# A one-core retention and mixture-of-experts layer: queries projected by feature with pair-swapped partners, keys and values in one product

**Profile.** How to read it: one execution, slowest core, us unless ns; L and a number is a source line. 1 busy time by engine, 2 the same in 40 slices (tenths; PEclk the granted TensorE clock), 3 DMA queues, 4 the chain that set the end, 5 groups by cost and what they waited for, 6 DMA issues and landing times.

```text
span 617.1 us, 23955 instructions
## 1 busy us (share of the span) xinstructions
PE 513.4 (83%) x8787; PEld 449.4 (73%) x8787; DVE 427.2 (69%) x1217; ACT 338.1 (55%) x932; POOL 332.9 (54%) x372
## 2 busy tenths in 40 slices
PE   4867998799999999988899999999999998885000
PEld 3755766577777777766799999999999998784000
DVE  6958789699999999999444444444444457553676
ACT  5753766467777777766455444445554455454221
POOL 7730078777777777750146666566666556433000
PEclk9995899889999999999899999999999999998555
DMA  8860003932222222223167777777777768883996
GB/s 237 266 89 18 12 20 119 248 114 79 70 71 70 70 81 72 71 78 135 59 226 254 252 250 244 246 257 257 255 250 255 249 228 288 291 293 120 309 291 210
DMA packets 85563, 108.02 MB, mean 175 GB/s; under 512 B 13430, under 2 KB 67969, under 8 KB 85392
## 3 DMA queue, kind: packets, MB, share of 16 engines
q1 hardware_dynamic: 72784, 86.41, 44.5%
q0 software_dynamic: 8416, 17.13, 8.5%
q10 hardware_dynamic: 4320, 3.93, 2.0%
HBM read 33.61 MB, written 23.32 MB: 92 GB/s over the span
## 4 chain that ended last, share of the span: by engine, by line
PE 50%; DVE 27%; issue 11%; DMA 6%; SPq 3%; ACT 2%; DVEq 1%; POOL 0%; ACTq 0%; POOLq 0%
PE bank L1174 19%; PE bank L1183 18%; DVE xall L783 9%; DMA work<-y_d 4%; DVE rstd L767 4%; DVE t L758 3%; DVE t L754 2%; PE bank L1164 2%; DVE sg L748 2%; PE bank L1043 1%; PE bank L995 1%; DVE bst L693 1%; PE bank L977 1%; PE bank L1059 1%; SPq L297 1%
## 5 line engine op out<-in xcount | busy, mean ns | idle before, releaser
L467 POOL DMA_INDIRECT y_d<-work,yi x135 | 131.8, 976 | 142.9 <-DVE work L906 112.5
L445 POOL DMA_INDIRECT xs_d<-work,posu x128 | 124.8, 975 | 39.4 <-issue 38.7
L1174 PE MATMUL bank<-work 128*128 128x256 f32 (+1 forms) x632 | 133.6, 355 | 8.1 <-issue 7.1
L1183 PE MATMUL bank<-work 128*128 128x128 f32 x1080 | 133.6, 275 | 0.4 <-DVE work L900 0.4
L1183 PEld LDWEIGHTS bank<-work 128*128 128x128 f32 x1080 | 126.8, 192 | 0.6 <-DVE work L900 0.6
L1174 PEld LDWEIGHTS bank<-work 128*128 128x128 f32 x632 | 104.7, 192 | 19.7 <-issue 8.9
L900 DVE TENSOR_TENSOR work<-bank,work 128x256 f32<-128x256 f32 (+1 forms) x79 | 30.5, 386 | 123.9 <-PE bank L1183 122.4
L640 ACT ACTIVATE work<-bank,work 128x256 f32<-128x256 f32 (+1 forms) x316 | 113.9, 450 | 0.1
L633 ACT ACTIVATE work<-bank 128x256 f32<-128x256 f32 (+1 forms) x79 | 27.8, 353 | 128.7 <-PE bank L1164 128.7
L783 DVE TENSOR_TENSOR xall<-bank,tab 128x512 f32<-128x512 f32 x128 | 78.9, 674 | 0.0
L517 ACT ACTIVATE qz<-bank,tab 128x256 f32<-128x256 f32 x128 | 50.2, 475 | 27.9 <-PE bank L1030 27.9
(11 more groups left out here) (149 smaller groups left out, 774.4 us busy)
## 6 DMA issues: line engine op xcount, KB each, us to landing
work<-stagef SPq DMA_DIRECT2D x79, 578.0 KB, 3.6
work<-y_d SPq DMA_DIRECT2D x16, 512.0 KB, 5.3
work<-xs_d SPq DMA_DIRECT2D x56, 133.0 KB, 3.0
xall<-in_x SPq DMA_DIRECT2D x17, 256.0 KB, 4.0
out<-work SPq DMA_DIRECT2D x16, 256.0 KB, 3.3
xin<-s_all ACTq DMA_DIRECT2D x30, 128.0 KB
xall<-in_x SPq DMA_DIRECT2D x12, 320.0 KB, 4.1
tab<-tables SPq DMA_DIRECT2D x1, 2242.0 KB, 11.1
```

The costliest lines, as they stand in the source:

```text
L445: eng.indirect_dma_start(xs_d, bass.IndirectOffsetOnAxis(ap=posu[:, t, k:k + 1], axis=0), xn[:, t, :], None).then_inc(sem(f"rows_sent{j % ...
L467: eng.indirect_dma_start(y_d, bass.IndirectOffsetOnAxis(ap=yi[:, b, s:s + 1], axis=0), yb[:, b, s, :], None, bounds_check=TOPK * TOK - 1, ...
L1174: mm(BS[c][:, par * ET:par * ET + rows], wb[:, b, c * P:(c + 1) * P], xT[:, par, 0:rows], start=True, stop=True).then_inc(sem("layer1"), 1)
L1183: ins = mm(bank[:, s * DM:(s + 1) * DM], hT[:, par, c, s * P:(s + 1) * P], wb[:, b, W1W + c * DM:W1W + (c + 1) * DM], start=(c == 0), stop ...
```

**Starting point.**

| | kernel before |
|---|---|
| median of 3 runs | 616.56 us |
| profiled execution, its own time | 618.95 us |
| its span in the trace | 617.1 us |
| PE (TensorE matmul) busy | 513.4 us, 83% |
| DVE (VectorE) busy | 427.2 us, 69% |
| ACT (ScalarE) busy | 338.1 us, 55% |
| POOL (GpSimd) busy | 332.9 us, 54% |
| chain that ended last | PE 50%, DVE 27%, issue 11%, DMA 6%, SPq 3%, ACT 2% |

**Reference program.**

```python
xn = _layernorm(x)                      # x: 8 sequences x 1024 tokens x 128 features
Q, K, V = (einsum('bsd,hud->bshu', xn, W) for W in (WQ, WK, WV))   # 16 heads of 8
Q, K = xpos_rotate(Q), xpos_rotate(K)
    # per pair of features: (x0*cos - x1*sin, x0*sin + x1*cos)
QK = einsum('bihd,bjhd->bhij', Q, K)
R = einsum('bhij,bjhd->bihd', QK * D[None], V)     # D: causal decay of each head
s = group_norm(R, gamma, beta, h) @ WO
g = silu(moe(xn))                       # 8 experts, top 2, erf gelu, 512 hidden
return x + s * g
```

**Change tried.** Queries are now projected with features on the partitions: the weights are the stationary operand and the 256 tokens of the pair stream past. A second product with the columns of WQ swapped in pairs gives each feature's partner, so that the rotation of queries is one multiply of [Q, partner] by [cos, sin] tables laid out the same way, and the addition. Keys and values of 128 tokens come from one product (`wkv`, 256 columns) into BB. Keys are rotated as before, with tokens on the partitions, and only they are transposed. One addition makes rotated queries and keys (`qkf`). ScalarE reads queries from `qkf` in SBUF; the copy of queries and keys is two instructions; the output copy `s_out` comes behind `v_out`, and the output product `through_wo` behind the key and value product. The tables keep their total size.

```diff
-                for w in range(2):
-                    eng.tensor_copy(wqk[:, w], BK[4 + w][:, 0:DM])
+                eng.tensor_copy(wqq[:, 0], BK[4][:, 0:DM])
+                for z in range(2):
+                    eng.tensor_copy(wqq[:, 1].rearrange("p (n two) -> p n two", two=2)[:, :, z],
+                                    BK[4][:, 0:DM].rearrange("p (n two) -> p n two", two=2)[:, :, 1 - z])
+                eng.tensor_copy(wkv[:, 0], BK[5][:, 0:DM])
...
             def rotate(m, q):
-                eng.wait_ge(sem("qk_projected"), m + 1)
-                eng.tensor_tensor(t1[:], BA[:], cosT[:, q], ALU.mult).then_inc(sem("position_parts"), 1)
-                src = BA[:].rearrange("p (n two) -> p n two", two=2)
-                dst2 = t2[:].rearrange("p (n two) -> p n two", two=2)
-                for z in range(2):
-                    eng.tensor_tensor(dst2[:, :, z], src[:, :, 1 - z], sinT[:, q, :, z], ALU.mult).then_inc(sem("position_parts"), 1)
-                eng.wait_ge(sem("position_parts"), 3 * (m + 1))
-                eng.tensor_tensor(qf[:].rearrange("p a k w -> p (a k w)"), t1[:], t2[:], ALU.add).then_inc(sem("rotated"), 1)
+                eng.wait_ge(sem("q_projected"), m + 1)
+                eng.tensor_tensor(t12[:, :, 0:2 * P], BA[:].rearrange("p (k w) -> p k w", k=2), turnsT[:, q], ALU.mult).then_inc(sem("position_parts"), 1)
+                eng.wait_ge(sem("v_kept"), m + 1)
+                k = BB[:].rearrange("p (a k d) -> p a k d", a=2, k=2)[:, :, 0]
+                eng.tensor_tensor(t12[:, 0, 2 * P:].rearrange("p (a d) -> p a d", a=2), k, cosT[:, q], ALU.mult).then_inc(sem("position_parts"), 1)
+                src = k.rearrange("p a (n two) -> p a n two", two=2)
+                to = t12[:, 1, 2 * P:].rearrange("p (a n two) -> p a n two", a=2, two=2)
+                for z in range(2):
+                    eng.tensor_tensor(to[:, :, :, z], src[:, :, :, 1 - z], sinT[:, q, :, :, z], ALU.mult).then_inc(sem("position_parts"), 1)
+                eng.wait_ge(sem("position_parts"), 4 * (m + 1))
+                if due(m):
+                    eng.wait_ge(sem("qz_kept"), m)
+                    eng.wait_ge(sem("q_kept"), m)
+                eng.tensor_tensor(qkf[:], t12[:, 0], t12[:, 1], ALU.add).then_inc(sem("rotated"), 1)
...
             def q_and_k(m, par):
                 eng.wait_ge(sem("turned"), m + 1)
                 if due(m - 1):
                     eng.wait_ge(sem("retained"), m - 1)
-                eng.activation(qk[:, par].rearrange("p k t -> p (k t)"), BB[:], ACT.Copy).then_inc(sem("qk_kept"), 1)
+                eng.activation(qk[:, par, 1], BB[:, 0:2 * P], ACT.Copy).then_inc(sem("k_kept"), 1)
+                eng.activation(qk[:, par, 0], qkf[:, 0:2 * P], ACT.Copy).then_inc(sem("q_kept"), 1)
             def q_by_head(m, par):
-                eng.wait_ge(sem("turned"), m + 1)
+                eng.wait_ge(sem("rotated"), m + 1)
                 for hh in range(4):
-                    ins = eng.activation(qz[:, par, hh], BB[:, 0:2 * P], ACT.Identity, scale=T("hmask")[:, hh:hh + 1])
+                    ins = eng.activation(qz[:, par, hh], qkf[:, 0:2 * P], ACT.Identity, scale=T("hmask")[:, hh:hh + 1])
                 ins.then_inc(sem("qz_kept"), 1)
             def v_out(m, par):
-                eng.wait_ge(sem("v_projected"), m + 1)
+                eng.wait_ge(sem("kv_projected"), m + 1)
...
-                if last:
-                    s_out(n)
                 if front:
                     v_out(n + 4, q % 2)
...
+                if last:
+                    s_out(n)
...
-            def project_qk(par, m, count):
+            def project_q(par, m, count):
                 eng.wait_ge(sem(f"xn_T_in{par}"), 16 * count)
                 if due(m):
                     eng.wait_ge(sem("deltas_kept"), 2 * m)
-                for a in range(2):
-                    ins = mm(BA[:, a * 256:(a + 1) * 256], xin[:, par, a * P:(a + 1) * P], wqk[:].rearrange("p k d -> p (k d)"), start=True, stop=True)
-                ins.then_inc(sem("qk_projected"), 1)
+                for k in range(2):
+                    ins = mm(BA[:, k * 256:(k + 1) * 256], wqq[:, k], xin[:, par], start=True, stop=True)
+                ins.then_inc(sem("q_projected"), 1)
-            def project_v(par, m):
+            def project_kv(par, m):
                 if due(m):
-                    eng.wait_ge(sem("qz_kept"), m)
-                    eng.wait_ge(sem("qk_kept"), m)
+                    eng.wait_ge(sem("k_kept"), m)
                 for a in range(2):
-                    ins = mm(BB[:, a * DM:(a + 1) * DM], xin[:, par, a * P:(a + 1) * P], wvc[:], start=True, stop=True)
-                ins.then_inc(sem("v_projected"), 1)
+                    ins = mm(BB[:, a * 256:(a + 1) * 256], xin[:, par, a * P:(a + 1) * P], wkv[:].rearrange("p k d -> p (k d)"), start=True, stop=True)
+                ins.then_inc(sem("kv_projected"), 1)
...
             def turn(m):
-                for w in range(2):
-                    for a in range(2):
-                        ins = eng.transpose(BB[:, w * 256 + a * P:w * 256 + (a + 1) * P], qf[:, a, w], ident)
+                for a in range(2):
+                    ins = eng.transpose(BB[:, a * P:(a + 1) * P], qkf[:, 256 + a * P:256 + (a + 1) * P], ident)
                 ins.then_inc(sem("turned"), 1)
             def scores(n, par):
                 eng.wait_ge(sem("qz_kept"), n + 1)
+                eng.wait_ge(sem("k_kept"), n + 1)
...
             def cross(k, par):
+                eng.wait_ge(sem("q_kept"), k + 1)
                 eng.wait_ge(sem("states"), k + 1)
...
                 if front:
-                    project_qk(p, n + 4, i + 3)
+                    project_q(p, n + 4, i + 3)
+                    project_kv(p, n + 4)
                 if last:
                     through_wo(n)
-                if front:
-                    project_v(p, n + 4)
```

More of the change, by code:

```diff
@@ L56, in constants @@
     cos, sin = np.cos(nang), np.sin(nang)
-    ct = np.zeros((P, QPS, 2, 2, DM)); st = np.zeros_like(ct)
+    kc = np.zeros((P, QPS, 2, DM)); ks = np.zeros_like(kc)
+    qcs = np.zeros((DM, QPS, 2, 2, P))
+    sign = np.where(dim % 2 == 0, -1.0, 1.0)
     for q in range(QPS):
@@ L61, in constants @@
             rel = (ps % CH) - CH // 2
[L62 to L66, removed]
+            up, down = (gam[hf][None, :] ** (s * rel[:, None]) for s in (1.0, -1.0))
+            kc[:, q, a] = cos[ps][:, dim // 2] * down
+            ks[:, q, a] = sin[ps][:, dim // 2] * down * sign
+            qcs[:, q, 0, a] = (cos[ps][:, dim // 2] * up).T
+            qcs[:, q, 1, a] = (sin[ps][:, dim // 2] * up * sign).T
+    c["cos"], c["sin"], c["turns"] = kc.reshape(P, -1), ks.reshape(P, -1), qcs.reshape(P, -1)
     cdec = gam[hf] ** float(CH)
@@ L81, in constants @@
     c["gidx"] = np.broadcast_to(np.concatenate([np.arange(NFULL), np.arange(NHALF)]), (P, NET))
-    late = ("cos", "sin", "cdecs", "kept", "hmask", "causal", "heads")
+    late = ("cos", "sin", "turns", "cdecs", "kept", "hmask", "causal", "heads")
     c = {n: c[n] for n in sorted(c, key=lambda n: n in late)}
@@ L150, in moe_retention @@
         wrow = sb("wrow", [P, 4, DM])
-        wqk = sb("wqk", [P, 2, DM])
-        wvc = sb("wvc", [P, DM])
+        wqq = sb("wqq", [P, 2, DM])
+        wkv = sb("wkv", [P, 2, DM])
         gwr = sb("gwr", [NE, DM])
@@ L199, in moe_retention @@
         xin = sb("xin", [P, 2, 2 * P])
-        t1 = sb("t1", [P, 512]); t2 = sb("t2", [P, 512])
+        t12 = sb("t12", [P, 2, 512])
         place = places(xall)
@@ L203, in moe_retention @@
         vexp = place(2, 4, 4, 2, 32)
-        qf = sb("qf", [P, 2, 2, DM])
+        qkf = sb("qkf", [P, 512])
         qk = sb("qk", [P, 2, 2, 2 * P])
@@ L525, in v_out @@
                     eng.wait_ge(sem("v_spread"), m - 1)
-                eng.activation(vpl[:, par].rearrange("p a d -> p (a d)"), BB[:, 0:256], ACT.Copy).then_inc(sem("v_kept"), 1)
+                eng.activation(vpl[:, par], BB[:].rearrange("p (a k d) -> p a k d", a=2, k=2)[:, :, 1], ACT.Copy).then_inc(sem("v_kept"), 1)
             def spread_v(k, par):
@@ L716, in projections @@
                 eng.wait_ge(sem("weights_turned"), 4)
-                for w in range(2):
-                    eng.tensor_copy(wqk[:, w], BK[4 + w][:, 0:DM])
+                eng.tensor_copy(wqq[:, 0], BK[4][:, 0:DM])
[3 more added lines that the diff above has]
+                eng.tensor_copy(wkv[:, 0], BK[5][:, 0:DM])
                 step(eng.tensor_reduce(vmean[:], BK[6][:, 0:DM].rearrange("p (h u) -> p h u", u=DH), AX.X, ALU.add))
                 step(eng.tensor_scalar(vmean[:], vmean[:], 1.0 / DH, None, ALU.mult))
-                step(eng.tensor_tensor(wvc[:].rearrange("p (h u) -> p h u", u=DH), BK[6][:, 0:DM].rearrange("p (h u) -> p h u", u=DH),
+                step(eng.tensor_tensor(wkv[:, 1].rearrange("p (h u) -> p h u", u=DH), BK[6][:, 0:DM].rearrange("p (h u) -> p h u", u=DH),
```

(29 more changed lines are left out.)

**Effect.** New time over old: 1.0329, so slower.

The kernel after takes 636.4 us (median; 634.82 to 639.83), against 616.57 us for the kernel before (4 runs of each): 1.0329 times as long, 95% interval 1.0281 to 1.0378. That is about 20 us slower. The span of the profiled execution went from 617.1 to 635.9 us, while the profiled execution of the kernel before was itself 2.4 us slower than its median.

A forecast was written before the change was run, and what follows sets the result against it. The prediction took VectorE to bound the retention: 0.15 us more rotation work and 0.05 us of waits, about 0.2 us per slot, make 5.5 us over 28 slots. It forecast 621.5 us, range 615.5 to 628.

The forecast's parts named there:

- the sign: Whole kernel: slower by over 0.2%, chance 0.70; faster by over 0.2% had 0.17, within 0.2% had 0.13.
- VectorE sets the pace of the retention: Retention, 160 to 240 us: VectorE is busy 79.6 of 80 us and bounds a slot of about 7 us.
- The rotation costs 0.15 us more per slot on VectorE: Rotation on VectorE: five instructions instead of four, 1.64 us instead of 1.49, so 0.15 us more in each slot.
- semaphore waits: VectorE, each slot: three more waits, nearly always met in time, allowed 0.05 us.
- The move of the output product: TensorE's slot: with it moved behind, the values' copy should still end before VectorE asks for the bank.
- No stall for the values' copy: Key half of the rotation on VectorE: it now needs this copy, which should end in time; no stall counted.
- TensorE gets 0.2 us more and stays just behind VectorE: TensorE's slot: 1.13 us replaces 0.61, half of the transposes' 0.66 us goes; about 0.2 us more, still behind VectorE.
- 28 slots in the steady state: Retention: some 28 of the 32 slots run VectorE-bound; at about 0.2 us more each they make 5.5 us.

**Why the prediction was wrong.**

The forecast was 621.5 us (615.5 to 628), some 5 us slower by the rotation's added work. The kernel took 636.4 us. It was slower, but by 20 us: the sign was right and the size was not. The sign is in part luck, since the cost that it was forecast from, work added on VectorE, counts for nothing in the kernel after, as shown below.

**Main cause.** The output product was moved to the end of TensorE's slot, directly ahead of the variance product of the group norm, first of the next slot. The program lets that product start only when ScalarE has copied the output product out of the bank that the two share. In the kernel after, TensorE stands still 0.87 us there in every slot, and had stood 0.22 us. The way from the end of the output product over its copy to the variance product took 0.67 us before the change too, but the values' product ran on TensorE during 0.44 us of it. Putting the old order back, with all the other changes kept, brought the kernel from 636.4 to 623.9 us; making only the new order in the kernel before brought it from 616.0 to 628.7 us, with the same wait of 0.86 us. So the order is worth about 12 of the 20 us. In both of these kernels the product on TensorE and its copy on ScalarE were moved together.

**VectorE sets the pace of the retention: right before, wrong after.** The prediction took the pace of VectorE (busy 79.6 of 80 us) as the frame for the sum. It was true of the kernel before. After the change TensorE's order, with the wait in it, sets a slot (the time of one pair of tiles) of 7.79 us, where it had been 7.01 us. This is shown by taking two multiplies, 0.5 us of VectorE work, out of each slot of the changed kernel: it took 636.6 us, the same time.

**The rotation costs 0.15 us more per slot on VectorE: right, but it sets the time only in the old order.** The parts of its multiplies were estimated at 674, 409 and twice 277 ns, together 1.64 us; they took 679, 423 and twice 281 ns, together 1.66 us, against 1.49 us before. With the order put back, VectorE led again, and the slot was 7.17 us, 0.16 us over the kernel before. The prediction had 0.2 us, with 0.05 us in it for semaphore waits, which did not show. That kernel took 623.9 us, inside the range that was forecast for the change. The Trainium skill, in Perfetto Trace Analysis, section Optimizing Scalar/DVE Operations, puts the data-access overhead of a VectorE instruction on PSUM at about 125 ns. By that figure, splitting one instruction in two costs an estimated 125 ns. The trace roughly agrees: two halves of 281 ns replace one part of 409 ns, which is 153 ns more of recorded time.

**The move of the output product was looked at for the wrong wait: this is the step that failed.** The prediction asked whether the values' copy would still come before VectorE wants its bank, and left it there. It did not ask who waits for the output product's own copy, and so put a growing wait of TensorE at nothing. The time in which the values' product ran on TensorE was what covered that copy; with the values' product moved ahead of the output product, nothing does. All the durations were in the trace of the kernel before: 0.14 us from the end of the product to the copy, 0.38 us for it, 0.15 us to the next product, and a DMA issue of 0.49 us on ScalarE's queue, which the new order puts ahead of the copy. That makes 0.67 us without the DMA issue (measured so when the copy was moved ahead of it; that kernel took 631.4 us) and 0.87 us with it.

**No stall for the values' copy: wrong, but without effect.** VectorE did wait 0.37 us per slot for that copy. The 0.5 us freed by leaving out the two multiplies changed nothing, so this wait was not on the path. With the old order put back it was all but gone, 0.3 us in 14 slots.

**TensorE gets 0.2 us more and stays just behind VectorE: the first half right by luck, the second wrong.** The forecast had 1.13 us in place of 0.61 us for the product of keys and values, which is +0.52 us, and half of 0.66 us off for the transposes, which is -0.33 us. They measured +0.42 and -0.22 us. Both terms were 0.1 us off, and the two errors cancel in the net 0.2 us. And the forecast put no wait into TensorE's slot. TensorE was busy 76.25 of 80 us, which is 6.7 us of a slot of 7.0; 0.2 us of added work and the standing wait of 0.87 us make 7.7 to 7.8 us, and the measured slot is 7.79 us. In the old order, with all the other changes kept, the variance product had no wait at all, and TensorE instead waited 0.42 us per slot for VectorE's rotated queries and keys: there TensorE did stay behind VectorE, as forecast. Once TensorE sets the pace, work added to it counts nearly in full: widening the values' product of the kernel before to 256 columns, 0.42 us, lengthened the slot by 0.03 us in the old order (3.2 us of kernel time) and by 0.39 us in the new one (14.3 us).

**28 slots in the steady state: too many.** Of the 31 distances between the slots' reciprocals in the kernel before, 19 lie between 6.99 and 7.03 us, 18 of them in a row; the others are from 4.76 to 11.06 us. The forecast's own sum, 616.56 us and 5.5 us for 28 slots, also gives 622.1 us and not the 621.5 us that it named.

**What makes up the 20 us.** Order makes about 12 us; the rest, 7.9 us, is what the change costs in the old order. In the traces the time from the first to the last reciprocal is 4.9 us longer there than before (232.9 against 228.0 us): 2.9 us in the 18 steady distances that follow one another, which is the 0.16 us of each slot, 0.5 us in the seven ahead of them and 1.5 us in the six behind. The other 3 us were not traced to a place. The traced execution of the kernel before was itself 2.4 us slower than its median, so the two traces show less of a difference than the medians. The shares hold for this way of counting: with the order changed first, it costs 12.7 us, and the other 7 us are then what the rest of the change adds to a slot that TensorE sets, from 7.61 to 7.79 us.

The Trainium skill, in Perfetto Trace Analysis, section Matmuls under Optimizing Tensor Performance, says that independent groups should rotate through different PSUM banks, so that emptying one overlaps the next group's products. The trace agrees as far as it goes: the wait is between two products that share a bank. In this kernel they write different halves of it. A separate bank for them was not tried, so what it would save is not shown.

**What to carry to other kernels.**

When a change moves a product in an engine's order, list what ran between it and the next user of its bank: that work was hiding a copy. Price the bare hand-over of the bank from the trace (end of product, copy, next product), and add whatever else stands in the copying engine's queue, a DMA issue too. When two engines are within some per cent of each other, write the slot of both as a sum with its waits; the one that seems second can become the limit with a few tenths of a microsecond.

**What was not expected of the hardware.**

A DMA issue on ScalarE's queue takes 0.50 us of that queue, and though it is not counted as busy, it held the next copy back by 0.20 us in each slot; moving it behind the copy was worth 4 to 5 us over the kernel. ScalarE's mask multiplies (L521 after) took 497 ns each reading SBUF and 475 ns reading PSUM before (L517), so reading the rotated queries from SBUF made them no faster.
